# Attention states kept in 64 columns without zero blocks, and y's eight terms summed partly on POOL

## The edit

k2 is spread by ACT into `k2h`, one zero-padded 32-column weight tile per head, so that increments of four heads are accumulated by four times as many matmuls, each 64 columns wide, into 64 columns of PSUM. `mask_state` becomes one copy. States are 64 columns wide. `from_state` uses the per-head masked `q2Th` as weights in four matmuls of 64 columns where one of 256 columns stood, and they are issued behind the scores of the phase instead of between them; the unmasked copy `q2T` goes. POOL adds the terms 4 and 5 of y to the terms 6 and 7 (`add_terms`), and PE sums six terms by transposes, one step later and behind the first expert half.

```diff
-        q2T = four("q2T", [P, P])
-        q2Th = two("q2Th", [P, GH, P])
+        q2Th = four("q2Th", [P, GH, P])
+        k2h = four("k2h", [P, NG, GH, GH * D])
-        dS = four("dS", [P, NSUB, GH * ZF])
-        S_lo = [sb(f"S_lo{c}", [P, GH * ZF]) for c in range(NCH)]
-        S_mid = [sb(f"S_mid{c}", [P, GH * ZF]) for c in range(NCH)]
+        dS = four("dS", [P, NSUB, ZF])
+        S_lo = [sb(f"S_lo{c}", [P, ZF]) for c in range(NCH)]
+        S_mid = [sb(f"S_mid{c}", [P, ZF]) for c in range(NCH)]
+        qY = two("qY", [P, P, 2])
...
             # increments
-                for u in range(NSUB if c < NCH - 1 else 1):
-                    rows = slice(u * SUB, (u + 1) * SUB)
-                    for gr in range(NG):
-                        mm = pe.matmul(p_ds[32 * gr:32 * gr + 32, u, :],
-                                       rot[b][rows, 3 * C + 32 * gr:3 * C + 32 * gr + 32],
-                                       kv[b][rows, gr * GH * ZF:(gr + 1) * GH * ZF],
-                                       start=True, stop=True, skip_group_check=True)
+                for h in range(GH):
+                    for u in range(NSUB if c < NCH - 1 else 1):
+                        rows = slice(u * SUB, (u + 1) * SUB)
+                        for gr in range(NG):
+                            mm = pe.matmul(p_ds[32 * gr:32 * gr + 32, u, :], k2h[b][rows, gr, h, :],
+                                           kv[b][rows, (gr * GH + h) * ZF:(gr * GH + h + 1) * ZF],
+                                           start=(h == 0), stop=(h == GH - 1), skip_group_check=True)
...
             # from_state(..., h)
-                mm = pe.matmul(p_z[half][to, gi * GH * ZF:(gi + 1) * GH * ZF], q2T[c % 4][rows, cols], S[rows, :],
-                               start=(gi == 1), stop=True, skip_group_check=True)
+                mm = pe.matmul(p_z[half][to, (gi * GH + h) * ZF:(gi * GH + h + 1) * ZF], q2Th[c % 4][rows, h, cols],
+                               S[rows, :], start=(gi == 1 and h == 0), stop=True, skip_group_check=True)
...
             # scores_and_states
-                for u in range(NSUB):
-                    for half in range(2):
-                        if exists(at):
+                if exists(at):
+                    for u in range(NSUB):
+                        for half in range(2):
                             score(at, c, gi, half, u)
-                        if exists(old):
-                            from_state(old, co, 1 - gi, half, u)
+                if exists(old):
+                    for h in range(GH):
+                        for u in range(NSUB):
+                            for half in range(2):
+                                from_state(old, co, 1 - gi, half, u, h)
...
             # sum_y
+                pe.wait_ge(qY_ready, at(1))
                 terms = qZ[c % 2][:, :].rearrange("p (hd i) -> p i hd", i=D)
-                for i in range(D):
-                    mm = pe.matmul(p_y[:, 0:P], terms[:, i, :], ident, start=(i == 0), stop=(i == D - 1),
+                pairs = qY[c % 2][:, :, :].rearrange("p hd i -> p i hd")
+                for i in range(D - 2):
+                    term = terms[:, i, :] if i < D - 4 else pairs[:, i - (D - 4), :]
+                    mm = pe.matmul(p_y[:, 0:P], term, ident, start=(i == 0), stop=(i == D - 3),
                                    is_transpose=True)
...
             # PE's step
                 run(experts_0, at, c, 1)
+                run(sum_y, at, c, -1)
...
                 run(project, at, c, 3)
-                run(sum_y, at, c, 0)
...
             # ACT, mask_state
-                for r in range(GH):
-                    cols = slice(r * ZF, (r + 1) * ZF)
-                    cp = nc.scalar.activation(dS[c][:, 0:us, cols], p_ds[:, 0:us, cols], ACT.Copy,
-                                              scale=cst[:, C_HEAD + r:C_HEAD + r + 1])
+                cp = nc.scalar.copy(dS[c][:, 0:us, :], p_ds[:, 0:us, :])
...
             # ACT, new: spread_k2, behind front in its step
+                heads = k2h[c % 4][:, :, :, :].rearrange("p g h (r j) -> p g (h r) j", r=GH)[:, :, 0:GH * GH:GH + 1, :]
+                nc.scalar.copy(heads, rot[c % 4][:, 3 * C:4 * C].rearrange("p (g h j) -> p g h j", g=NG, h=GH)).then_inc(k2h_ready, 1)
...
             # ACT, front
-                nc.scalar.copy(q2T[c % 4][:, :], p_tt[:, P:2 * P]).then_inc(q2T_ready, 1)
...
             # POOL, new: add_terms, between rotate_0 and add_states in its step
+                terms = qZ[c % 2][:, :].rearrange("p (hd i) -> p hd i", i=D)
+                nc.gpsimd.tensor_tensor(qY[c % 2][:, :, :], terms[:, :, D - 4:D - 2], terms[:, :, D - 2:D],
+                                        ALU.add).then_inc(qY_ready, 1)
...
             # POOL, once at the start
+            for b in range(4):
+                nc.gpsimd.memset(k2h[b][:, :, :, :], 0.0).then_inc(k2h_zero, 1)
```

More of the change, by code:

```diff
@@ L140, in attention_moe_kernel @@
         p_qk = bank[0]
-        p_ds = bank01[:, :, 0:GH * ZF]
+        p_ds = bank01[:, :, 0:ZF]
         p_vl = p_y = p_out = bank[1]
@@ L157, in attention_moe_kernel @@
         y_mm, out_mm = sem("y_mm"), sem("out_mm")
-        q2T_ready = sem("q2T_ready")
+        qY_ready = sem("qY_ready")
+        k2h_zero, k2h_ready = sem("k2h_zero"), sem("k2h_ready")
         mask_ok, w_bits_ok = sem("mask_ok"), sem("w_bits_ok")
@@ L267, in transpose_x @@
                 if not is_peeled(at, 0, 2):
-                    pe.wait_ge(q2T_ready, at(-1))
+                    pe.wait_ge(q2Th_ready, at(-1))
                 pe.transpose(p_tt[:, 2 * P:3 * P], xn[c % 2][:, :], ident).then_inc(x_mm, 1)
@@ L374, in increments @@
                     pe.wait_ge(vl_ready, at(2))
+                pe.wait_ge(k2h_ready, at(1))
                 b = c % 4
-                for u in range(NSUB if c < NCH - 1 else 1):
-                    rows = slice(u * SUB, (u + 1) * SUB)
-                    for gr in range(NG):
-                        mm = pe.matmul(p_ds[32 * gr:32 * gr + 32, u, :],
-                                       rot[b][rows, 3 * C + 32 * gr:3 * C + 32 * gr + 32],
-                                       kv[b][rows, gr * GH * ZF:(gr + 1) * GH * ZF],
-                                       start=True, stop=True, skip_group_check=True)
+                for h in range(GH):
[5 more added lines that the diff above has]
+                                           start=(h == 0), stop=(h == GH - 1), skip_group_check=True)
                 mm.then_inc(ds_mm, 1)
@@ L390, in score, with from_state @@
                 mm = pe.matmul(p_s2[half][cols, gi * GH * SUB:(gi + 1) * GH * SUB], k2T[p][rows, cols],
-                               q2Th[p][rows, :, cols], start=True, stop=True, skip_group_check=True)
+                               q2Th[c % 4][rows, :, cols], start=True, stop=True, skip_group_check=True)
                 if u == NSUB - 1:
                     mm.then_inc((s2_first if gi == 0 else s2_mm)[half], 1)
-            def from_state(at, c, gi, half, u):
+            def from_state(at, c, gi, half, u, h):
                 if c == 0 and u == 0:
@@ L403, in from_state @@
                 to = slice((u ^ half) * SUB, ((u ^ half) + 1) * SUB)
-                mm = pe.matmul(p_z[half][to, gi * GH * ZF:(gi + 1) * GH * ZF], q2T[c % 4][rows, cols], S[rows, :],
-                               start=(gi == 1), stop=True, skip_group_check=True)
-                if u == NSUB - 1 and gi == 1:
+                mm = pe.matmul(p_z[half][to, (gi * GH + h) * ZF:(gi * GH + h + 1) * ZF], q2Th[c % 4][rows, h, cols],
+                               S[rows, :], start=(gi == 1 and h == 0), stop=True, skip_group_check=True)
+                if u == NSUB - 1 and gi == 1 and h == GH - 1:
                     mm.then_inc(z_first[half], 1)
@@ L423, in scores_and_states @@
                     if gi == 0:
-                        pe.wait_ge(q2T_ready, old(1))
+                        pe.wait_ge(q2Th_ready, old(1))
                         if co == 0:
@@ L588, in gates, with spread_k2 @@
                                      accum_out=exp_sum[c % 2][:, :]).then_inc(exp_ready, 1)
+            def spread_k2(at, c):
+                act.wait_ge(rot_ready[1], at(1))
+                if is_peeled(at, 0, 1):
+                    act.wait_ge(k2h_zero, 4)
+                heads = k2h[c % 4][:, :, :, :].rearrange("p g h (r j) -> p g (h r) j", r=GH)[:, :, 0:GH * GH:GH + 1, :]
+                nc.scalar.copy(heads, rot[c % 4][:, 3 * C:4 * C].rearrange("p (g h j) -> p g h j", g=NG, h=GH)).then_inc(k2h_ready, 1)
             def front(at, c):
@@ L594, in front @@
                 for r in range(GH):
-                    head = nc.scalar.activation(q2Th[c % 2][:, r, :], p_tt[:, P:2 * P], ACT.Copy,
+                    head = nc.scalar.activation(q2Th[c % 4][:, r, :], p_tt[:, P:2 * P], ACT.Copy,
                                                 scale=cst[:, C_HEAD + r:C_HEAD + r + 1])
                 head.then_inc(q2Th_ready, 1)
```

(11 more changed lines are left out.)

## The computation

```python
xn = _layernorm(x)
q1, k1, q2, k2 = rotary(proj(Wq1)), rotary(proj(Wk1)), rotary(proj(Wq2)), rotary(proj(Wk2))
v = proj(Wv)
s1 = einsum('bqhd,bkhd->bhqk', q1, k1)
s2 = einsum('bqhd,bkhd->bhqk', q2, k2)
pattern = where(causal, s1 / D * (s2 / D), 0.0)
y = einsum('bhqk,bkhd->bqhd', pattern, v)
s = y @ Wout.T
gate = softmax(xn @ Wg); top_val, top_idx = top_k(gate, 2); top_w = top_val / (sum(top_val) + 1e-9)
out = sum(top_w * (xn @ We)[top_idx])
x = x + s * silu(out)
```

## Baseline

| what | value |
|---|---|
| time, median of 3 | 258.72 us |
| profiled execution: time, span | 258.97 us, 257.2 us |
| PE matmul busy | 244.2 us (95%) x4290 |
| DVE busy | 231.0 us (90%) x736 |
| POOL busy | 218.7 us (85%) x373 |
| ACT busy | 214.5 us (83%) x900 |
| chain that ended last | PE 85%, issue 5%, SPq 3%, DMA 2% |
| mean granted TensorE clock | 0.987 of full speed |

### Profiler output for the unedited kernel

The page is one execution under the profiler, slowest core; times in us unless marked ns, Lnnn a source line. Parts: engine busy times, 40 slices in busy tenths (PEclk is TensorE's granted clock), DMA queues, the critical chain, the costliest instruction groups (busy, mean ns, idle before and its releaser), DMA issues.

```text
span 257.2 us, 11735 instructions
## 1 busy us (share of the span) xinstructions
PE 244.2 (95%) x4290; PEld 166.7 (65%) x4290; DVE 231.0 (90%) x736; ACT 214.5 (83%) x900; POOL 218.7 (85%) x373
## 2 busy tenths in 40 slices
PE   6959999999999999999999999999999999999882
PEld 2325567766766777666767777766766777766551
DVE  0797999999999999999999999999999999998572
ACT  2477988899989998899989998898989998997831
POOL 2698999789988999889988999889988999887421
PEclk9998999999999999999999999999999999999997
DMA  5910000000000000000000000000000000000000
GB/s 135 320 41 5 0 4 3 13 15 6 13 13 10 15 14 13 13 10 11 13 10 13 14 15 13 13 14 4 15 13 10 15 14 13 13 14 13 14 23 20
DMA packets 11111, 6.03 MB, mean 23 GB/s; under 512 B 944, under 2 KB 11056, under 8 KB 11056
## 3 DMA queue, kind: packets, MB, share of 16 engines
q1 hardware_dynamic: 10624, 5.09, 6.9%
q10 hardware_dynamic: 432, 0.20, 0.3%
HBM read 3.19 MB, written 2.10 MB: 21 GB/s over the span
## 4 chain that ended last, share of the span: by engine, by line
PE 85%; issue 5%; SPq 3%; DMA 2%; ACT 1%; DVE 1%; POOL 0%; POOLq 0%; DVEq 0%; ACTq 0%
PE bank L390 13%; PE bank L454 13%; PE bank L471 10%; PE bank L293 10%; PE bank L295 7%; PE bank L294 7%; PE bank L379 7%; PE bank L288 4%; PE bank L315 3%; PE bank L270 3%; PE bank L481 2%; PE bank L328 2%; DMA x_sb<-in_L_attn_x 2%; SPq L237 2%; PE bank L364 1%
## 5 line engine op out<-in xcount | busy, mean ns | idle before, releaser
L558 ACT ACTIVATE wF<-bank,exp_chosen 128x128 f32<-128x128 f32 x256 | 81.7, 497 | 19.6 <-PE bank L295 15.7
L662 POOL TENSOR_TENSOR kv<-rot,vl 128x1024 f32<-128x1024 f32 x32 | 62.5, 1954 | 0.1
L888 DVE TENSOR_TENSOR qZ<-bank,rot 128x512 f32<-128x512 f32 x64 | 41.2, 686 | 4.7 <-PE bank L454 4.0
L767 DVE TENSOR_TENSOR trig<-bank,cst 128x512 f32<-128x512 f32 (+2 forms) x96 | 42.3, 495 | 3.0 <-PE bank L288 3.0
L390 PE MATMUL bank<-q2Th,k2T 32*64 32x256 f32 x512 | 43.5, 399 | 1.2 <-ACT q2Th L595 0.9
L868 DVE TENSOR_TENSOR s2m<-bank,cst 128x512 f32<-128x512 f32 x64 | 42.9, 671 | 0.0
L454 PEld LDWEIGHTS bank<-kv,s2m 64*64 64x64 f32 x2048 | 33.3, 134 | 14.1 <-issue 14.0
L293 PE MATMUL bank<-w_hi,xnT_hi 128*128 128x512 f32 (+1 forms) x84 | 39.9, 475 | 0.3 <-issue 0.3
L844 DVE TENSOR_REDUCE f<-wF 128x128 f32<-128x1024 f32 x32 | 38.6, 1207 | 0.1
L454 PE MATMUL bank<-kv,s2m 64*64 64x64 f32 x2048 | 38.0, 221 | 0.6 <-issue 0.6
L595 ACT ACTIVATE q2Th<-bank,cst 128x128 f32<-128x128 f32 x128 | 36.8, 385 | 0.0
(11 more groups left out here) (79 smaller groups left out, 550.3 us busy)
## 6 DMA issues: line engine op xcount, KB each, us to landing
out<-res SPq DMA_DIRECT2D x32, 64.0 KB, 1.5
x_sb<-in_L_attn_x SPq DMA_DIRECT2D x7, 256.0 KB, 4.5
w_e<-in_L_ffn_We SPq DMA_DIRECT2D x1, 512.0 KB, 4.0
x_sb<-in_L_attn_x SPq DMA_DIRECT2D x1, 192.0 KB, 2.4
cst<-shape_consts SPq DMA_DIRECT2D x1, 166.5 KB, 3.1
w_raw<-in_L_attn_Wk ACTq DMA_DIRECT2D x1, 64.0 KB, 2.2
x_sb<-in_L_attn_x SPq DMA_DIRECT2D x1, 64.0 KB, 2.0
w_raw<-in_L_attn_Wv ACTq DMA_DIRECT2D x1, 64.0 KB, 2.6
```

Of the source, the lines that this page charges most:

```text
L558: mul = nc.scalar.activation(wF[c % 2][:, :, e], p_f[:, (e - half * EB) * C:(e - half * EB + 1) * C], ACT.Copy, scale=exp_chosen[c % 2][:, ...
L662: nc.gpsimd.tensor_tensor(kv[c % 4][:, :].rearrange("p (h d i) -> p h d i", h=H, d=D), k1.unsqueeze(2).to_broadcast([P, H, D, D]), v.unsqu ...
L767: return nc.vector.tensor_tensor(trig[:, :, cols].rearrange("p s (n i) -> p s n i", i=D), qk.unsqueeze(1).to_broadcast([P, 2, n, D]), tab. ...
L888: nc.vector.tensor_tensor(qZ[c % 2][:, half * BANK:(half + 1) * BANK].rearrange("p (s d i) -> p s d i", d=D, i=D), p_z[half][:, :].rearran ...
```

## A guess before measuring

The prediction took PE to bound the kernel, at 7.21 us a step over some 35 steps. Its terms, -0.22 + 0.17 + 0.08 = +0.03 us a step, about +1 us, gave 259.8 us, within 253.5 to 269 us.

## Measured

Change in run time: +18.1%.

The kernel after takes 306.23 us (median of 4, 305.01 to 307.85) against 259.18 us before; the ratio is 1.181, with a 95% interval of 1.173 to 1.189. That is 47 us slower, far outside the range of 253.5 to 269 us. Times here are medians of all executions; a ratio with its interval leaves out the few that ran in a slower state.

What follows compares the result with a forecast made beforehand.

Steps and rivals of the forecast that it cites:

- PE bounds the kernel, and only what PE gains or loses counts: Whole step: the chain of waits is PE work end to end, 7.21 us a step; savings on ACT and POOL bring nothing.
- The transposes: Sum over y on PE: two of eight transposes go, saving 0.22 us a step, 7.8 us in all.
- The increments: 64 passes for 16 at an assumed 11 ns each: 0.70 us and a fill, some 0.17 us more a step.
- the slow case: Increments: the pace of issue limits the 64 short passes, at 17 ns each, 1.09 us.
- The phases of scores and states: Two phases a step: short state passes on idle array rows beside the scores add 0.04 us each, 0.08 us together.
- The slow end of the range: Whole kernel: issue at 17 ns a pass, 269 us; chance of slower by over 0.5%: 0.44.
- its way to a faster kernel: Array tiles, not issue, limit short passes; increments stay at 0.59 us, kernel 254.5 us; chance of faster by over 0.5%: 0.38.

## Looking back

### Why the prediction was wrong

The main cause of the measured 47 us is that the matmuls of the states were cut into four times as many short ones. That alone, with the same streamed columns and the same results (the short state reads put behind the scores of their phase, as in the change), takes the kernel from 260.0 to 309.1 us. The order is hardly the reason: with half of the reads ahead of the scores, the changed kernel took 307.0 us for 306.2 us. It acts in two ways: the short passes take longer than the long ones, and in dense trains PE executes its instructions faster than they come and stands still in the middle of its work (a stall: an idle stretch of over 0.15 us in which PE waits for nothing that the profile shows). Only a third piece, smaller, comes from the new place of the sum over y.

- **"PE bounds the kernel, and only what PE gains or loses counts" was right for the kernel before.** The work taken off ACT (busy 199.0 us for 214.5 us) gained nothing. But the prediction took PE's execution as the only way in which PE can be slow; neither PE's supply with instructions nor PE's slack towards ACT was in the sum.
- **The transposes: right in size, wrong in what they are worth.** Six take 0.69 us where eight took 0.89 us, a gain of 0.20 us for the 0.22 us forecast. But the prediction treated the move of the sum behind the first expert half as free. At its old place it filled the time in which ACT empties the PSUM bank of the second expert half (four copies, 1.28 us); without it PE waits for them and starts the next half late. That half of the change alone, with the states as they were, takes 273.1 us: half a microsecond more in each step, 7.7 us for 7.2 us.
- **The increments (k2 times the outer products): forecast 0.17 us more, measured 0.84 - 0.59 = 0.25 us.** Sixty-four passes took 13 ns each in the chain, between the 11 ns assumed and the 17 ns of the slow case.
- **The phases of scores and states: forecast 0.04 us more each, measured 0.35 us.** The prediction let short passes run freely on idle rows of the array. In the trace after, 24 of the 32 passes of a phase did; the last seven waited 0.3 us, until the long score passes ahead of them had ended. With half of the state reads ahead of the scores a phase fell from 0.99 to 0.64 us. Yet that kernel took 307.0 us, no less than the 306.2 us of the change, as its stalls rose from 10.7 to 19.5 us and smaller pieces took the rest of the gain.
- **The stalls: not in the prediction at all.** This is the step that failed by leaving a term at nothing: 13 stalls, 10.7 us in sum, in the profiled run of the change; before, three with 0.9 us. Twelve of the 13 end 2.2 to 2.9 us after the start of the last packet of 16.4 KB of PE's instructions, and lie whole packets apart (multiples of 122.6 passes, within two). Increments and block product are now 256 instructions in 1.93 us. The Trainium skill, page "Advanced Engine Details and Errata", section "ISA Cache", states a line of 16 KB, 256 instructions; the packets of the trace, 0.92 MB in 56, agree. Two runs with 5570 passes each show that it is the train: with the passes taken out of the increments, right ahead of the block product, 283.9 us and 4.4 us of stalls; with as many taken out of the state reads, 301.0 us and 14.8 us of stalls. The passes left out are worth about the same in both, some 17 us by their rows (0.56 us a step in the increments, 0.7 us in three steps of four in the state reads), so the 17 us between the two come from elsewhere: 10.4 us are the stalls themselves, and what makes up the rest was not told apart.
- **The slow end of the range.** Issue at 17 ns a pass was taken as the worst case, 269 us. It could not hold the result because it prices one place and not three effects. (By the prediction's own terms this end is a little higher: -0.22 + 0.50 + 0.08 = 0.36 us over 35 steps give 271 us. Likewise its way to a faster kernel, with the increments at 0.59 us, gives 253.8 us and not 254.5 us. Neither matters beside 306 us.)

For the kernel after, from the steps of its trace: a step lasts about 8.4 us in the mean of four with the stalls taken off (8.8, 8.0, 8.6 and 8.3 us), 1.2 us over the 7.2 us before; some 0.5 us of that is the moved sum (from the run of that half alone), 0.5 us the phases (0.7 us in three steps of four), 0.2 us the increments. Over 32 to 34 steps these are, as an estimate, some 17, 16 and 6 us, and with 10 us more of stalls they come to 49 us, near the 47.5 us that the span grew by. But they are no independent terms: the change to the states without the moved sum takes 310.0 us, with stalls of 19.8 us. The granted clock has no share in it: 0.988 in the profiled run of the change, 0.987 before.

What stays open: that PE stands for want of instructions is read from when and where it stands, as the profile has no row for it. Whether the stalls would go if the same instructions were spread evenly over the step is not known; no run moved the increments away from the block product. The split alone was not run with its reads between the scores, in the order of the kernel before. Nor was the splitting of increments and of state reads run apart on the kernel before, so their shares are from the trace.

### What to carry to other kernels

Count instructions as well as streamed columns. Where small array tiles let passes overlap, look for the densest runs of 100 to 250 PE instructions in a step, weight loads included, and compare their time with what an instruction packet takes in the trace until PE goes on (here 2.2 to 2.9 us from its start). Where they are much quicker (here 256 in 1.9 us), a split matmul can be paid for in stalls at the packet boundaries that fall there, and the one change here that made PE faster beside such a train gained nothing. It is no sharp limit: with 256 in 3.1 us at the densest, 4 us of stalls were left. Before moving work between two uses of one PSUM bank, ask what its old place was hiding.

### What the runs showed of the hardware that was not expected

- PE's instructions come in packets of 16.4 KB, and a stall of PE ended 2.2 to 2.9 us after the start of one, in the change and in the kernel before alike (2.2 to 2.7 us there). In the change the stalls lie whole packets apart, multiples of 122.6 passes within two.
- After a stall of 2.07 us, in the changed kernel with its sum over y put back, the granted clock was 0.66 in the mean of the 5 us from 240 us on. It does not follow every long stall: with half of the state reads ahead of the scores PE stood for 2.03 us and the clock stayed at full speed (0.988 over the span, with 19.5 us of stalls), where two runs with as much in stalls had 0.967 and 0.973.
- Short passes queue behind long ones that are issued ahead of them, even on free tiles of the array: the last 7 of 32 came 0.3 us late, and an order with half of them in front took that away.
